# Conditioning angles on 128 partitions by 128 columns, one rounding operation, and a later fill of ones

### What is the reference?

```python
freqs = jnp.arange(1, NUM_FREQ + 1) * (2.0 * np.pi / BASE_PERIOD)     # NUM_FREQ = 32
ph = noise_levels * freqs                                             # 256 x 32
emb = jnp.concatenate([jnp.sin(ph), jnp.cos(ph)], axis=-1)            # 256 x 64
cond = jax.nn.silu(emb @ f_w1 + f_b1) @ f_w2 + f_b2                   # 256 x 16
...
# in each of 4 blocks of the second network
scale = cond @ sw + sb
bias = cond @ bw + bb
y = xn * (1.0 + scale) + bias
```

```python
vn_hid = relu(_ln(vn_tmp @ vn_W1[l - 1] + vn_b1[l - 1], vn_g[l - 1], vn_beta[l - 1]))
vn = vn_hid @ vn_W2[l - 1] + vn_b2[l - 1]
```

### What was edited?

The angle tile takes 128 partitions: partitions 0 to 63 hold the 64 features of nodes 0 to 127, partitions 64 to 127 those of nodes 128 to 255. So the noise levels and `fw1` are each loaded in two parts, the frequency constants are set on four groups of 32 partitions in place of two, and the matmul with `fw1` becomes two, of which the second waits for the first. Adding and subtracting the rounding constant is one operation with two steps. The fills of `tabw`, and the weight loads that follow them, move behind the loops of the first network.

```diff
-CONSTS = 18
+CONSTS = 24
...
-        emb = region(7)[0:2 * NF, 0:N]
-        turns = region(7)[0:2 * NF, N:2 * N]
-        turn_part = region(7)[0:2 * NF, 2 * N:3 * N]
+        emb = region(7)[:, 0:P]
+        turns = region(7)[:, N:N + P]
+        turn_part = region(7)[:, 2 * N:2 * N + P]
...
 # SyncE
-            sp.dma_start(emb, A["node_vec1"].rearrange("n a -> a n").to_broadcast([2 * NF, N])).then_inc(noise_in, 16)
-            sp.dma_start(fw1[:], A["L1_gnn_f_w1"]).then_inc(noise_in, 16)
+            for t in range(NT):
+                both = slice(t * 2 * NF, (t + 1) * 2 * NF)
+                sp.dma_start(emb[both, :], A["node_vec1"].rearrange("n a -> a n")[:, t * P:(t + 1) * P].to_broadcast([2 * NF, P])
+                             ).then_inc(noise_in, 16)
+                sp.dma_start(fw1[both, :], A["L1_gnn_f_w1"]).then_inc(noise_in, 16)
...
-            sp.wait_ge(tab_ones, 2)
-            load_tab(0, 0)
-            load_tab(1, 0)
-
             def edge_group(g):
...
             conv_weights(LAYERS - 1)
+            sp.wait_ge(tab_ones, 2)
+            load_tab(0, 0)
+            load_tab(1, 0)
...
 # GpSimd
-            for k in range(2):
-                half = slice(NF * k, NF * (k + 1))
+            for k in range(4):
+                rows_k = slice(NF * k, NF * (k + 1))
                 pool.wait_ge(consts_set, 11 + 3 * k)
...
-            link(pool.tensor_scalar(turns, turns, ROUND, None, ALU.add))
-            link(pool.tensor_scalar(turns, turns, -ROUND, None, ALU.add))
+            link(pool.tensor_scalar(turns, turns, ROUND, -ROUND, ALU.add, ALU.add))
...
-            pool.wait_ge(angle_set, 1)
-            pool.memset(tabw[0:2 * 32, :, :], 1.0).then_inc(tab_ones, 1)
-            pool.wait_ge(tab_ones, 1)
-            pool.memset(tabw[2 * 32:4 * 32, :, :], 0.0).then_inc(tab_ones, 1)
-            pool.wait_ge(tab_ones, 2)
...
+            pool.wait_ge(ln_est, 2 * LAYERS)
+            pool.wait_ge(vn_est, LAYERS - 1)
+            pool.memset(tabw[0:2 * 32, :, :], 1.0).then_inc(tab_ones, 1)
+            pool.wait_ge(tab_ones, 1)
+            pool.memset(tabw[2 * 32:4 * 32, :, :], 0.0).then_inc(tab_ones, 1)
+            pool.wait_ge(tab_ones, 2)
             inverse_root(LN_L0_LAST)
...
 # ScalarE
-            act.activation(emb, turns, ACT.Sin, bias=zero[0:2 * NF, :]).then_inc(emb_set, 1)
+            act.activation(emb, turns, ACT.Sin, bias=zero).then_inc(emb_set, 1)
...
 # TensorE
-            mm(PS[0:NC, 6, 0:N], fw1[:], emb, True, True).then_inc(cond_a, 1)
+            for t in range(NT):
+                both = slice(t * 2 * NF, (t + 1) * 2 * NF)
+                if t:
+                    pe.wait_ge(cond_a, 1)
+                mm(PS[0:NC, 6, t * P:(t + 1) * P], fw1[both, :], emb[both, :], True, True).then_inc(cond_a, 1)
...
 # VectorE
-            dve.wait_ge(cond_a, 1)
+            dve.wait_ge(cond_a, NT)
```

More of the change, by code:

```diff
@@ L255, in gnn_stack_kernel @@
         rden = sb("rden", [P, NT * HEADS])
-        emb = region(7)[0:2 * NF, 0:N]
-        turns = region(7)[0:2 * NF, N:2 * N]
-        turn_part = region(7)[0:2 * NF, 2 * N:3 * N]
-        freq = sb("freq", [2 * NF, 4])
-        freq_i = sb("freq_i", [2 * NF, 1], I32)
-        fw1 = sb("fw1", [2 * NF, NC])
+        emb = region(7)[:, 0:P]
+        turns = region(7)[:, N:N + P]
+        turn_part = region(7)[:, 2 * N:2 * N + P]
+        freq = sb("freq", [P, 4])
+        freq_i = sb("freq_i", [P, 1], I32)
+        fw1 = sb("fw1", [P, NC])
         fw2 = sb("fw2", [NC, NC])
@@ L516, in _ @@
                       allow_small_or_imprecise_dtypes=True).then_inc(consts_set, 1)
-            for k in range(2):
-                half = slice(NF * k, NF * (k + 1))
+            for k in range(4):
+                rows_k = slice(NF * k, NF * (k + 1))
                 pool.wait_ge(consts_set, 11 + 3 * k)
-                pool.iota(freq_i[half, :], pattern=[[0, 1]], base=1, channel_multiplier=1).then_inc(consts_set, 1)
-                pool.memset(freq[half, 1:2], 0.25 * k).then_inc(consts_set, 1)
-                pool.memset(freq[half, 2:3], float(np.pi / 2) * k).then_inc(consts_set, 1)
+                pool.iota(freq_i[rows_k, :], pattern=[[0, 1]], base=1, channel_multiplier=1).then_inc(consts_set, 1)
+                pool.memset(freq[rows_k, 1:2], 0.25 * (k % 2)).then_inc(consts_set, 1)
+                pool.memset(freq[rows_k, 2:3], float(np.pi / 2) * (k % 2)).then_inc(consts_set, 1)
             pool.wait_ge(zeroed, 1)
@@ L530, in _ @@
             pool.wait_ge(consts_set, CONSTS)
-            pool.wait_ge(noise_in, 16 * 5)
+            pool.wait_ge(noise_in, 16 * 7)
             link(pool.tensor_scalar(freq[:, 0:1], freq_i[:], float(np.float32(TWO_PI / 16)), None, ALU.mult))
@@ L764, in _ @@
                 count(i)
-            pe.wait_ge(noise_in, 16 * 5)
+            pe.wait_ge(noise_in, 16 * 7)
             pe.wait_ge(emb_set, 1)
-            mm(PS[0:NC, 6, 0:N], fw1[:], emb, True, True).then_inc(cond_a, 1)
+            for t in range(NT):
[3 more added lines that the diff above has]
+                mm(PS[0:NC, 6, t * P:(t + 1) * P], fw1[both, :], emb[both, :], True, True).then_inc(cond_a, 1)
             def turn(tr, ready, value):
```

### What did one profiled run look like?

One profiled execution on the slowest core, in us unless ns is written; L12 is line 12 of the kernel. 1 busy time (PEld: TensorE's weight loads), 2 busy tenths in 40 slices (PEclk: granted clock), 3 DMA queues, 4 the chain that ended last, 5 costly groups with the idle time before them and its releaser, 6 DMA issues.

```text
span 876.7 us, 10578 instructions
## 1 busy us (share of the span) xinstructions
PE 783.7 (89%) x2958; PEld 504.2 (58%) x2958; DVE 622.5 (71%) x1603; ACT 209.4 (24%) x436; POOL 132.4 (15%) x146
## 2 busy tenths in 40 slices
PE   5898899898898899899899899788979996996998
PEld 2555456465466665666566564476656583582673
DVE  8876576576585533534543563699999999999995
ACT  6533133123121211211211211502502403403300
POOL 7000000000001000000000000621351271250000
PEclk9899999899999899999999999899989998998999
DMA  5812322223220423433232100561542352330000
GB/s 202 303 55 102 109 106 97 108 77 127 108 103 28 152 70 115 152 112 116 108 114 108 61 1 0 183 233 37 184 121 72 112 153 82 98 109 1 0 1 24
DMA packets 39255, 88.64 MB, mean 101 GB/s; under 512 B 3906, under 2 KB 4175, under 8 KB 39215
## 3 DMA queue, kind: packets, MB, share of 16 engines
q1 hardware_dynamic: 34496, 72.71, 23.3%
q0 software_dynamic: 4720, 15.47, 5.9%
HBM read 87.12 MB, written 1.05 MB: 101 GB/s over the span
## 4 chain that ended last, share of the span: by engine, by line
PE 47%; DVE 27%; issue 16%; DVEq 7%; POOL 1%; DMA 1%; ACT 1%; ACTq 0%; SPq 0%; POOLq 0%
PE PS L744 36%; DVE big L1505 8%; PE PS L1038 5%; DVE tail L1496 4%; DVEq L1475 3%; DVE tail L1515 2%; DVE prods L1515 2%; DVEq L1479 2%; DVE h L1123 1%; PE PS L1052 1%; DVE big L1379 1%; PE PS L900 1%; PE PS L753 1%; DVEq L1505 1%; DVE big L1367 1%
## 5 line engine op out<-in xcount | busy, mean ns | idle before, releaser
L744 PE MATMUL PS<-big 128*128 128x512 f32 (+1 forms) x368 | 142.6, 541 | 0.8 <-DVE big L1394 0.7
L1496 DVE SCALAR_TENSOR_TENSOR tail<-big,coef 128x448 f32 (+3 forms) x216 | 130.8, 617 | 3.5 <-issue 3.4
L1505 DVE TENSOR_TENSOR big<-big,tail 128x448 f32 (+3 forms) x216 | 121.0, 560 | 3.8 <-DVE tail L1496 2.7
L744 PEld LDWEIGHTS PS<-big 128*128 128x128 f32 x368 | 71.0, 200 | 66.8 <-issue 56.6
L572 POOL DMA_INDIRECT big<-h_rows,src_i x59 | 78.5, 1331 | 81.9 <-PE PS L1038 61.6
L744 PE MATMUL PS<-hT,big 128*128 128x256 f32 (+1 forms) x512 | 87.0, 329 | 2.5 <-ACT hT L674 2.5
L552 POOL TENSOR_TENSOR rstd<-var,minus_half 128x1 f32<-128x1 f32 x36 | 21.6, 601 | 440.8 <-DVE var L1097 438.7
L744 PEld LDWEIGHTS PS<-hT,big 128*128 128x128 f32 x512 | 77.5, 191 | 15.3 <-ACT hT L674 5.1
L1038 PE MATMUL PS<-big,hotd_more 128*128 128x512 f32 x176 | 76.5, 592 | 0.0
L1052 PE MATMUL PS<-hotd_more,tail 128*128 128x256 f32 x256 | 58.4, 382 | 0.0
L1038 PEld LDWEIGHTS PS<-big,hotd_more 128*128 128x128 f32 x176 | 33.4, 190 | 41.6 <-issue 41.6
(11 more groups left out here) (206 smaller groups left out, 1055.6 us busy)
## 6 DMA issues: line engine op xcount, KB each, us to landing
big<-in_edge_attr_dram SPq DMA_DIRECT2D x32, 512.0 KB, 3.3
big<-in_L_gnn_vn_W_dram SPq DMA_DIRECT2D x12, 1024.0 KB, 5.2
big<-in_L_gnn_m_w_dram SPq DMA_DIRECT2D x8, 1024.0 KB, 5.0
big<-in_L_gnn_gcn_W_dram SPq DMA_DIRECT2D x7, 1024.0 KB, 5.1
big<-in_L_gnn_wv_dram SPq DMA_DIRECT2D x4, 1024.0 KB, 5.1
big<-in_L_gnn_wq_dram SPq DMA_DIRECT2D x4, 1024.0 KB, 5.4
big<-in_L_gnn_wk_dram SPq DMA_DIRECT2D x4, 1024.0 KB, 5.6
big<-in_L_gnn_wo_dram SPq DMA_DIRECT2D x4, 1024.0 KB, 5.2
```

The lines of the kernel that those rows point to most:

```text
L744: return pe.matmul(o, lhsT, rhs, start=start, stop=stop)
L1496: dve.scalar_tensor_tensor(out=prod[:, slot, tiles, :], in0=xs[:, tiles, bass.ds(i1, EXT)], scalar=coef[:, row:row + 1], in1=xe[:, tiles, ...
L1505: dve.tensor_tensor(o, o, prod[:, slot, tiles, :], ALU.add)._wait_ge(path_step, max(product_at[slot], added_at[0])).then_inc(path_step, 1)
```

### How fast was the old version?

| | before |
|---|---|
| median of 3 runs | 875.48 us |
| profiled execution: time, span | 878.56 us, 876.7 us |
| PE busy | 783.7 us (89%) |
| DVE busy | 622.5 us (71%) |
| ACT busy | 209.4 us (24%) |
| POOL busy | 132.4 us (15%) |
| mean granted TensorE clock | 0.963 |

### What happened to the run time?

Run time stayed within half a per cent, down by 0.39%.

| | before | after |
|---|---|---|
| median of 17 runs each | 877.74 us | 874.07 us |
| lowest and highest | 874.60 to 880.53 us | 871.22 to 876.55 us |
| ratio after to before | | 0.9961, 95% interval 0.9947 to 0.9975 |
| profiled execution's span | 876.7 us | 871.7 us |
| POOL busy | 132.4 us | 126.3 us |

The kernel became 3.4 us faster by the ratio, with an interval of 2.2 to 4.6 us: 0.39% of the time (the medians differ by 3.7 us).

What follows compares the result with a forecast made beforehand. VectorE's one-hot operations, slowed by GpSimd, were taken to bound the counting in the first 35 us. Saving 2.3 us there, less 0.1 for the split matmul and 0.4 for the fills, gave 1.8 us faster: 873.6 us, range 870.0 to 877.6.

Steps and rivals of the forecast that it cites:

- The mechanism: First 35 us: angles not waited for, but GpSimd slows VectorE's one-hot operations, which the counting waits for; 5.4 us excess.
- the table loads leaving the early queue: Early load queue: moving the table loads out frees nothing that is waited for.
- The counting: First stage, one-hot rows counted by TensorE: 3.5 us excess falls to 1.2 us, 2.3 us saved.
- TensorE's first 24 matmuls: Start of the counting: they run at 0.21 us each until 10.35 us whatever VectorE does.
- the 28 tiles behind them: Counting after the first 24 matmuls: 12.6 us where 9.1 would do, 3.5 us excess over 10.8 us of GpSimd work.
- the overlap left over: Counting beside the shortened angles: 3.7 us of overlap left, at the same rate 1.2 us of excess.
- 0.32 to 1: Counting: rate of excess to GpSimd work, from 3.5 us over 10.8 us, kept the same for the new angles.
- The fills in the new place: Beside the first network's last virtual-node update: two fills of 1.05 us slow VectorE's tiny operations, costing 0.4 us.
- The split matmul: Matmul with `fw1`: second part waits for its first half, the first transposes stand behind it, costing about 0.1 us.
- the length of the angles: GpSimd, first stage: halved columns and one operation fewer shorten the angles from 13.3 to about 7 us.
- The strongest way to the other side: Virtual-node chain: fills hold VectorE 2.1 us; TensorE's lower clock loses 2.3 us; about 878 us; slower given 0.07.

### Why was the prediction right, and which of its terms were off?

**The main cause.** The kernel became 3.4 us faster (2.2 to 4.6) because GpSimd works less beside VectorE while VectorE makes the one-hot rows that the counting waits for. The 65 one-hot operations of that stretch took 18.34 us before and 14.40 us after; with nearly all of the angle operations left out they took 12.96 us, 0.199 us each, so GpSimd's work is the whole of the excess, 5.38 us before and 1.44 us after. Of the 3.94 us, 2.50 us came with the new shape of the angles and the single rounding operation, and 1.44 us with the fills that left the stage. The angles' result was never waited for: it is ready at 18.95 us before, and ScalarE takes the sine at 35.02 us.

**The mechanism was right.** The forecast was that the angles are off the path, that the one-hot operations beside them are on it, and that the table loads leaving the early queue free nothing. With only the angles and the rounding changed, and fills and loads left early, the stretch was 15.84 us; taking fills and loads out as well saved 1.44 us, and two fills alone cost that much (0.71 us each). With only the table loads moved in the kernel before, the stretch was 17.27 us, but GpSimd was ahead there before 17 us, while no table load is issued until 21.19 us. With the fills done three times the stretch grew to 21.22 us and the kernel took 0.27% more (0.11 to 0.43).

**The size was too small.** The forecast was 873.6 us, 1.9 us or 0.21% below the median of before that was known then (875.48 us; its sum gives 1.8 us); 3.4 us or 0.39% below the before of the same comparison was measured. That the median of 874.07 us still came out 0.5 us from the forecast is luck: the saving was forecast at about half its size, and the median of before was 877.74 us over 17 runs, 2.3 us above that of the first 3, and the two errors cancel. The range of 870.0 to 877.6 us holds it, and a change within 0.5% had been given 80 in 100. Three terms were off:

- The counting: 2.3 us forecast, 3.94 us measured in the stretch (18.34 to 14.40). The forecast took TensorE's first 24 matmuls as fixed until 10.4 us, which held (24 before and after), and then gave the 28 tiles behind them at least 9.1 us, plus 1.2 us for the overlap left over. They took 8.8 us (10.40 to 19.22) in all. The floor was wrong because VectorE is not level with TensorE at that point. During TensorE's slow start (24 matmuls in 5.15 us before, 0.21 us each, where the ten behind them take 0.17 us each) it runs ahead into the 8 buffers, and with GpSimd starting 1.3 us later and holding it for shorter times it was further ahead than before: 27 one-hot operations had started by 10.40 us, for 24. What GpSimd took early had not been free; it was missing later.

  And the remaining work cost less for each microsecond than the forecast had it: 1.44 us of excess over 8.8 us of angles, 0.16 to 1, where it took 0.32 to 1 from the kernel before. That rate was a mixture with the two fills, which cost 0.72 us each, but the old angles alone cost 0.30 to 1 (52 one-hot operations start by 19.01 us and take 14.35 us; at 0.199 us each they would take 10.35 us, so 4.0 us for 13.3 us of angles). The other step that missed is carrying this rate over to the new shape. A subtraction held a one-hot operation up by 0.54 us before and by 0.27 us now, in half, while it only became shorter from 0.72 to 0.48 us itself.
- The fills in the new place: 0.4 us forecast, none measured. The sixth virtual-node update takes 1.53 us from its inverse root to its last small operation with and without a fill beside it. But moving only the fills and the loads won nothing in the whole time, and why is open.
- The split matmul: 0.1 us forecast; from its start to the first transpose it went from 0.52 to 0.86 us, 0.34 us, part of it at half the clock.

Of the length of the angles, about 7 us was forecast and 8.8 us measured: half the columns took the subtraction from 0.72 to 0.48 us, not to 0.36.

**The strongest way to the other side did not happen.** It had the fills hold up the serial chain of the virtual node for 2.1 us, which the 1.53 us rule out, and TensorE's clock take back the 2.3 us. The mean granted clock was 0.9658 in the 17 runs of the changed kernel, and 0.9664 in the 26 runs of the kernel before in another comparison, so no loss of clock shows in the means.

**On the hold.** A one-hot operation that meets a fill lasts 1.12 us, for 1.05 us of fill; beside the subtraction it lasts 0.55 us now, for 0.48 us of subtraction. The Trainium skill, page "SBUF — State Buffer", section "Who interferes with whom", has VectorE in its fast modes and GpSimd share a pair of ports as an exclusive lock, where whichever issues first has it for the whole instruction. The fills and the subtractions agree with it. GpSimd's operations with one input and a scalar agree less: beside the one that runs from 8.23 to 9.33 us before, four one-hot operations start and none of them lasts over 0.49 us. Two rows of the timeline before:

```profile
8.23 1.10 POOL L535 TENSOR_SCALAR big<-big 64x256 f32<-64x256 f32 x1
...
8.33 0.49 DVE L1144 TENSOR_SCALAR big<-iota_b,dst_f 128x256 bf16<-128x256 bf16 x1
```

**What stays open.** With only the fills and loads moved, the stretch was 15.96 us and the lead at the second layer's norm 1.5 us, but the whole time was 1.0003 of before (0.9989 to 1.0017). It is the one change whose interval does not hold what its stretch won. Set side by side, stretch and time moved by -3.94 and -3.4 us in the changed kernel, -3.81 and -4.1 us with the rounding in two operations, -5.38 and -4.3 us without the angles, -2.50 and -1.4 us with the fills and loads left early, and +2.88 and +2.4 us with the fills three times. The granted clock of the runs with only fills and loads moved was lower by 0.002 in the mean; whether that came from the earlier counting or from chance isn't settled. Open too is why the old angles took 13.3 us in two traces and about 12.2 us in two others. By the times the parts alone (nothing for the fills and loads, 0.16% for the angles with the rounding) add up to less than the whole, 0.39%, but each interval is about 0.15% either way; the stretches tell them apart better: 1.3 to 1.4 us for the fills, 1.4 to 2.5 us for the angles with the rounding (1.4 from the kernel before with only the loads moved, 2.5 from the kernel before itself), and 0.13 us of that for the rounding.

### What carries over to other kernels?

An engine whose results nobody waits for can still be on the path: look for an operation of one shape that is slow beside it and fast when it is silent, multiply the difference by the count, and check the ceiling by leaving the work out. Then shorten that work by spreading it over more partitions, or move it beside a stage where VectorE's operations are tiny; here the same two fills cost 0.72 us each in one stage and nothing visible in the other, though the move alone did not show in the whole time. Halving the columns on twice the partitions halved what the subtractions held VectorE up, which the length of GpSimd's own operations did not tell. When an engine downstream is slow at first, do not count what is lost upstream in that time as free, since buffers turn it into a lead.

### What did the runs show of the hardware?

- Back-to-back fills on GpSimd (64x1024, 1.05 us) let exactly two one-hot operations of VectorE through each: 1.11 us a round, for 0.40 us undisturbed.
- The same early instructions interleave in more than one way: the angles ended at 18.95 us in one kernel and at 17.90 us in another whose program differs only in when later loads are issued, and the stretch differed by 1.07 us.
- Spells of half the granted clock, 3.4 us or more long, fall in other places after than before, and the lead of the one over the other moved by up to 2.4 us at a time with them. In the counting the spell cost nothing before, since VectorE set the pace there; in the second layer after, the lead fell by 1.7 us over one. The windows of TensorE in the kernel before (busy of PE, PEld, DVE, ACT, POOL, then PEclk), with VectorE's pace unchanged at half the clock:

```profile
27.00:28.00 1.00, 1.00 (x6) 0.54 (x5) 1.00 (x6) 0.00 (x0) 0.00 (x0) 0.50 1.05 399
28.00:29.00 1.00, 1.00 (x7) 0.72 (x5) 1.00 (x6) 0.62 (x2) 0.00 (x0) 0.50 1.06 397
```
